# Decoder layer with a routed expert stage: weight addresses ahead of the products, down products two tiles behind the up products

## The chip, the cores and the metric

One core of a Trainium2 chip runs the whole layer in one launch. The metric is the device time of that launch in microseconds, lower is better.

## The reference, cut to what matters

Two sequences of 1024 tokens of width 256 go through self-attention, cross-attention and a feed-forward layer of experts. Only the last matters here: 14 experts, hidden width 512, each token is given to its two likeliest experts, and their outputs are mixed by weight.

```python
x = layernorm(x)                                   # 2048 tokens x 256
top2_p, top2_i = top_k(softmax(x @ gate_w.T), 2)
w = top2_p / top2_p.sum(-1)
hh = gelu(x @ w1[e] + b1[e])                       # for the two experts e of a token
out_e = hh @ w2[e] + b2[e]
result = clip(x + w[:, 0:1] * out_0 + w[:, 1:2] * out_1, -100, 100)
```

## The kernel before, in words

The layer runs in stages: attention (about 0 to 520 us of the span), router (about 520 to 585 us), expert loop (about 588 to 745 us) and the mixing at the end. The router sorts the 4096 token-expert pairs by expert into NX = 45 tiles of 128 rows. Each tile belongs to one expert, and which one is known only on the chip: TE holds the number of each tile's expert, TE6 six of them packed into one integer. All weights lie in SBUF as pairs of float16 parts, high and low (W16).

Each engine has its own list for a tile, and semaphores tie them together.

- GpSimd (POOL) gathers the 128 rows of tile j by an indirect DMA (line 645) into one of two buffers XG, once the transposes of tile j-2 are done. In the same list it then scatters the finished rows of tile j-5 (line 638), once that tile's y_ready has come.
- TensorE (PE) does four things: `turn(c)` transposes a gathered tile (2 matmuls, line 1349; waits for the gather and for xl_ready of tile c-2). `hidden(c)` makes the up products (24 matmuls of 128 columns, line 1369; waits for xl_ready of its tile and act_ready of tile c-2). `give(c)` makes the down products (four pairs of matmuls of 512 and 256 columns, lines 1382 and 1385; waits for hl_ready of its tile and y_ready of tile c-2). `experts(j)`, once in six tiles, loads TE6 and unpacks six expert numbers (lines 1356 and 1357).
- ScalarE (ACT): `turn` copies the transposed tile to float16 (line 807); `hidden` loads the expert's number (line 812), waits for the up products, does a small copy to a scratch tile (line 663), four Gelus of 128 columns (line 820) and the float16 copy of the hidden rows (line 824).
- VectorE (DVE): `turn` makes the low part of the tile (line 1090, it raises xl_ready), `hidden` the low part of the hidden rows (line 1097, it raises hl_ready), `give` loads the expert's number (line 1102) and adds bias and the two halves of the down products (lines 1107 and 1111; the second raises y_ready).

The order in each list is written by hand. On PE: turn(j+1), hidden(j), give(j-1). On ACT: turn(j+1), hidden(j), in a loop of two tiles. On DVE: turn(j+1), hidden(j), give(j-1), in a loop of two tiles. PE's list is written out for all 45 tiles.

The weights of a matmul stand at an address that depends on the expert's number. The up products of a tile use 16 such addresses (4 column blocks, 2 row blocks, high or low part), the down products 4. PE's own instruction stream computes each of them in registers, directly ahead of the first matmul that uses it; the profile shows such a computation as FUSED_REGOPS on the queue PEldq. Line 1370 is the address of the up products, line 1383 that of the down products.

The hidden rows H16 stand in two buffers. ACT's hidden(c) therefore waits for down_done of tile c-2 and, for the two buffers HF of the Gelu, for hl_ready of tile c-2.

Of the kernel before, what the change touches and what calls it, by code (L numbers as in the profile page):

```python
# [6 lines left out]
ACT = mybir.ActivationFunctionType  # L7
BF16 = mybir.dt.bfloat16
F16 = mybir.dt.float16
# [5 lines left out]
P = 128  # L15
EPS = 1e-5
CREDIT = 1
BIG = -1.0e30
UP = 64.0
# [3 lines left out]
def decoder_layer(nc, x, ctx_in, w_down, w_qup, w_kvup, w_proj, w_qkv, b_qkv, w_out, b_out,  # L23
                  gate_w, w1, b1, w2, b2, out):
    B, T, D = x.shape
    S = ctx_in.shape[1]
    E, _, F = w1.shape
# [3 lines left out]
    C = D // P  # L31
    FC = F // P
# [9 lines left out]
    NX = (2 * T * B + E * (P - 1)) // P  # L42
# [13 lines left out]
    with ExitStack() as stack:  # L56
# [8 lines left out]
        def bank(k):  # L65
            return ps[:, k, :]
# [88 lines left out]
        KTBUF = sb("KTBUF", [P, 1, B * H * SP // 2])  # L155
# [64 lines left out]
        PACK = 6  # L220
# [6 lines left out]
        X16 = XN[:, 2:4, :].rearrange("p a d -> p (a d)").bitcast(F16).rearrange("p (a h c t) -> p a h c t", a=2, h=2, c=C)  # L227
        YS = XN[:, 4:6, :]
        HF = XT[:, 0, :].rearrange("p (a f) -> p a f", a=2)
        H16 = XT[:, 1, :].bitcast(F16).rearrange("p (a h f) -> p a h f", a=2, h=2)  # L230

        RET = BIGBUF[:, 0:2 * N * D].rearrange("p (k n d) -> p k n d", k=2, n=N)
        FINAL = BIGBUF[:, 2 * N * D:3 * N * D].rearrange("p (n d) -> p n d", n=N)
# [426 lines left out]
        def _(act):  # L660
# [140 lines left out]
            def turn(u, c):  # L801

                act.wait_ge(e["xg_transposed"], CREDIT + u * 2 + (c + 1))
                if not isinstance(u, int) or u * 2 + c >= 2:

                    act.wait_ge(e["up_done"], CREDIT + u * 2 + (c - 1))
                nc.scalar.activation(X16[:, c % 2, 0, :, :], bank(c % 2)[:, 0:D].rearrange("p (c t) -> p c t", c=C), ACT.Copy,
                                     scale=UP).then_inc(e["xh_ready"], 1)

            def hidden(u, c):  # L810

                ex_ = act.value_load(TE[0:1, bass.ds(u * 2 + c, 1)], min_val=0, max_val=E - 1)
                act.wait_ge(e["up_done"], CREDIT + u * 2 + (c + 1))
                if not isinstance(u, int) or u * 2 + c >= 2:

                    act.wait_ge(e["hl_ready"], CREDIT + u * 2 + (c - 1))
                    act.wait_ge(e["down_done"], CREDIT + u * 2 + (c - 1))
                apart(c % 2)
                for f in range(FC):
                    ins = nc.scalar.activation(HF[:, c % 2, f * P:(f + 1) * P], bank(2 + c % 2)[:, f * P:(f + 1) * P], ACT.Gelu,  # L820
                                               bias=b1T[:, f, bass.ds(ex_, 1)], scale=1.0 / (UP * UP))
                ins.then_inc(e["act_ready"], 1)
                act.wait_ge(e["act_ready"], CREDIT + u * 2 + (c + 1))
                nc.scalar.activation(H16[:, c % 2, 0, :], HF[:, c % 2, :], ACT.Copy, scale=UP).then_inc(e["hh_ready"], 1)  # L824

            act.wait_ge(te_ready, 1)
            turn(0, 0)
            turn(0, 1)
            hidden(0, 0)
            with act.Fori(0, (NX - 3) // 2) as u:  # L830
                for c in (1, 2):
                    turn(u, c + 1)
                    hidden(u, c)
            turn(0, NX - 1)
            hidden(0, NX - 2)
            hidden(0, NX - 1)
            for a in range(2):
                act.wait_ge(ys_stored[a], 16 * ((NX + 1 - a) // 2))
            for g in range(GROUPS):
# [5 lines left out]
        def _(dve):  # L845
# [241 lines left out]
            def turn(u, c):  # L1087

                dve.wait_ge(e["xh_ready"], CREDIT + u * 2 + (c + 1))
                nc.vector.scalar_tensor_tensor(out=X16[:, c % 2, 1, :, :], in0=bank(c % 2)[:, 0:D].rearrange("p (c t) -> p c t", c=C),  # L1090
                                               scalar=UP, in1=X16[:, c % 2, 0, :, :], op0=ALU.mult,
                                               op1=ALU.subtract).then_inc(e["xl_ready"], 1)

            def hidden(u, c):

                dve.wait_ge(e["hh_ready"], CREDIT + u * 2 + (c + 1))
                nc.vector.scalar_tensor_tensor(out=H16[:, c % 2, 1, :], in0=HF[:, c % 2, :], scalar=UP, in1=H16[:, c % 2, 0, :],  # L1097
                                               op0=ALU.mult, op1=ALU.subtract).then_inc(e["hl_ready"], 1)
# [17 lines left out]
            dve.wait_ge(b2_loaded, 16)  # L1116
            turn(0, 0)
            turn(0, 1)
            hidden(0, 0)
            for c in (1, 2):  # L1120
                turn(0, c + 1)
                hidden(0, c)
                give(0, c - 1)
            with dve.Fori(0, (NX - 3) // 2 - 1) as u:
                for c in (3, 4):
                    turn(u, c + 1)
                    hidden(u, c)
                    give(u, c - 1)
            turn(0, NX - 1)
            hidden(0, NX - 2)  # L1130
            give(0, NX - 3)
            hidden(0, NX - 1)
            give(0, NX - 2)
            give(0, NX - 1)

            for g in range(GROUPS):
# [15 lines left out]
        def _(pe):  # L1153
# [197 lines left out]

            PARTS = ((0, 0), (0, 1), (1, 0))

            def experts(j):

                x6 = pe.value_load(TE6[0:1, j // PACK:j // PACK + 1], min_val=0, max_val=E ** PACK - 1)
                return [(x6 // E ** k) % E if k + 1 < PACK else x6 // E ** k for k in range(PACK)]

            def hidden(u, c, ex_):

                pe.wait_ge(e["xl_ready"], CREDIT + u * 2 + (c + 1))
                if not isinstance(u, int) or u * 2 + c >= 2:

                    pe.wait_ge(e["act_ready"], CREDIT + u * 2 + (c - 1))
                for f in range(FC):

                    for k in range(C):
                        for q, (a, b) in enumerate(PARTS):
                            ins = mm(bank(2 + c % 2)[:, f * P:(f + 1) * P],  # L1369
                                     W16[:, bass.ds(ex_, 1), 0, a, k * F + f * P:k * F + (f + 1) * P].rearrange("p e x -> p (e x)"),  # L1370
                                     X16[:, c % 2, b, k, :], start=f == 0 and q == 0 and k == 0,
                                     stop=q == 2 and k == C - 1, skip_group_check=True)
                ins.then_inc(e["up_done"], 1)

            def give(u, c, ex_):

                pe.wait_ge(e["hl_ready"], CREDIT + u * 2 + (c + 1))
                if not isinstance(u, int) or u * 2 + c >= 2:

                    pe.wait_ge(e["y_ready"], CREDIT + u * 2 + (c - 1))  # L1380
                for f in range(FC):
                    mm(bank(4 + c % 2).rearrange("p (h d) -> p h d", h=2), H16[:, c % 2, 0, f * P:(f + 1) * P],  # L1382
                       W16[:, bass.ds(ex_, 1), 1, :, f * D:(f + 1) * D].rearrange("p e h x -> p (e h) x"),
                       start=f == 0, stop=False, skip_group_check=True)
                    ins = mm(bank(4 + c % 2)[:, 0:D], H16[:, c % 2, 1, f * P:(f + 1) * P],  # L1385
                             W16[:, bass.ds(ex_, 1), 1, 0, f * D:(f + 1) * D].rearrange("p e x -> p (e x)"),
                             start=False, stop=f == FC - 1, skip_group_check=True)
                ins.then_inc(e["down_done"], 1)

            pe.wait_ge(te_ready, 1)  # L1390
# [1 line left out]
            turn(0, 0)  # L1392
            turn(0, 1)
            of = experts(0)
            hidden(0, 0, of[0])
            for j in range(1, NX):
                if j + 1 < NX:
                    turn(0, j + 1)
                if j % PACK == 0:
                    last, of = of[-1], experts(j)  # L1400
                hidden(0, j, of[j % PACK])
                give(0, j - 1, of[(j - 1) % PACK] if j % PACK else last)
            give(0, NX - 1, of[(NX - 1) % PACK])

# [26 lines left out]
```

## Time and profile before

| | us |
|---|---|
| median of 3 runs | 783.2 |
| lowest and highest run | 782.68 and 785.73 |
| the profiled execution's own time | 780.39 |
| its span, first to last instruction | 778.6 |

A matmul's duration in a row includes its way through the array, so two that follow one another overlap; in the chain of work, overlap is taken out.

### The profile page before, as it was taken

How to read it: one execution, taken by the hardware profiler on the slowest of the kernel's cores; microseconds unless marked ns; L12 is line 12 of the kernel's file. 1: busy time of each engine (PE TensorE's matmuls, PEld its weight loads, DVE VectorE, ACT ScalarE, POOL GpSimd, SP SyncE). 2: the span in 40 equal slices, each digit the busy share in tenths (PEclk: the TensorE clock that was granted, in tenths of full speed). 3: DMA queues.
4: the chain of work that ended last, by engine and by line, in shares of the span. 5: the costliest groups of instructions: out<-in, count | busy, mean ns of one | idle time of the engine just before them, and what ended most of it. 6: DMA issues, size and time to landing. Idle time of an engine off the chain costs nothing.

```text
span 778.6 us, 14913 instructions
## 1 busy us (share of the span) xinstructions
PE 605.7 (78%) x4866; PEld 355.3 (46%) x4866; DVE 455.3 (58%) x847; ACT 388.5 (50%) x861; POOL 196.3 (25%) x330
## 2 busy tenths in 40 slices
PE   2868988988788988988987966878107999999910
PEld 1443433433343433333346645668105777777700
DVE  2476756757265767676233546645883555555558
ACT  1304545655545555565764627635215666666600
POOL 2210003020020000022431421211004666666422
PEclk9978999999999999999998998985558999999975
DMA  6570000005041000001753272336441222222263
GB/s 207 109 135 2 2 1 1 1 22 102 2 103 21 1 2 2 1 2 49 154 120 50 89 169 89 112 108 211 168 148 55 83 80 79 82 76 79 66 224 120
DMA packets 34107, 60.87 MB, mean 78 GB/s; under 512 B 4996, under 2 KB 23853, under 8 KB 33148
## 3 DMA queue, kind: packets, MB, share of 16 engines
q1 hardware_dynamic: 26144, 42.24, 21.2%
q0 software_dynamic: 4320, 11.80, 4.9%
q10 hardware_dynamic: 3580, 5.96, 2.1%
q8 instruction: 43, 0.70, 0.4%
q14 instruction: 20, 0.16, 0.1%
HBM read 43.21 MB, written 16.38 MB: 77 GB/s over the span
## 4 chain that ended last, share of the span: by engine, by line
PE 59%; DVE 21%; DMA 8%; issue 5%; ACT 3%; POOL 1%; ACTq 1%; SPq 0%; DVEq 0%; POOLq 0%
PE ps L1369 10%; PE ps L1236 9%; PE ps L1275 8%; PE ps L1382 6%; PE ps L1257 6%; DVE nmx L932 5%; PE ps L1303 3%; DMA BIGBUF<-query_parts 3%; DVE nm L932 3%; DVE BIGBUF L1142 3%; PE ps L1385 2%; PE ps L1239 2%; PE ps L1181 2%; DVE BIGBUF L984 2%; PE ps L1260 2%
## 5 line engine op out<-in xcount | busy, mean ns | idle before, releaser
L753 ACT ACTIVATE ARENA<-ps 128x512 f32<-128x512 f32 (+1 forms) x264 | 150.7, 598 | 96.0 <-PE ps L1257 48.0
L932 DVE TENSOR_REDUCE nmx<-ps 128x2 f32<-128x1024 f32 (+3 forms) x108 | 126.1, 1182 | 69.2 <-PE ps L1239 37.0
L1236 PE MATMUL ps<-BIGBUF 96*128 96x512 bf16 (+3 forms) x384 | 103.8, 343 | 26.4 <-DVE nmx L932 8.3
L932 DVE TENSOR_REDUCE nm<-ps 128x12 f32<-128x924 f32 (+4 forms) x76 | 73.9, 986 | 64.3 <-PE ps L1236 32.5
L1257 PE MATMUL ps<-BIGBUF 99*128 99x512 bf16 x288 | 103.6, 388 | 0.3 <-ACT ARENA L753 0.3
L1369 PE MATMUL ps<-XN,BIGBUF 128*128 128x128 f16 x1080 | 82.8, 224 | 0.5 <-DVE XN L1090 0.3
L1275 PE MATMUL ps<-ARENA,XN 128*32 128x512 f32 x432 | 78.0, 614 | 0.5 <-ACT ARENA L753 0.2
L1369 PEld LDWEIGHTS ps<-XN,BIGBUF 128*128 x1080 | 71.8, 98 | 10.0 <-issue 1.5
L623 POOL CAST MP<-nm 128x16 bf16<-128x16 f32 x32 | 8.1, 253 | 265.0 <-DVE scratch L941 140.5
L1236 PEld LDWEIGHTS ps<-BIGBUF 96*128 96x128 bf16 x384 | 37.1, 103 | 79.8 <-DVE nmx L932 22.1
L645 POOL DMA_INDIRECT XN<-by_token,index x45 | 49.1, 1091 | 78.3 <-DVE BIGBUF L984 54.5
L1382 PE MATMUL ps<-BIGBUF,XT 128*128 x180 | 61.3, 381 | 4.3 <-DVE XT L1097 3.7
L1097 DVE SCALAR_TENSOR_TENSOR XT<-XT 128x512 f16<-128x512 f32 x45 | 31.6, 702 | 54.7 <-ACT XT L824 54.7
L753 ACT ACTIVATE STG<-ps 128x512 f32<-128x512 f32 (+1 forms) x88 | 50.7, 598 | 22.5 <-PE ps L1257 14.5
L638 POOL DMA_INDIRECT by_choice<-XN,dest x45 | 44.4, 987 | 46.0 <-DVE XN L1111 46.0
L1239 PE MATMUL ps<-mask_ts,identb 128*128 128x128 bf16 x256 | 52.1, 235 | 0.0
L820 ACT ACTIVATE XT<-ps,b1T 128x128 f32<-128x128 f32 x180 | 51.3, 368 | 0.0
L1257 PEld LDWEIGHTS ps<-BIGBUF 99*128 99x128 bf16 x288 | 27.3, 99 | 47.9 <-ACT ARENA L753 23.7
L1385 PE MATMUL ps<-BIGBUF,XT 128*128 x180 | 49.1, 273 | 0.0
L1275 PE MATMUL ps<-STG,XN 128*32 128x512 f32 x144 | 39.4, 627 | 0.0
L663 ACT COPY scratch_act<-ones_act 128x1 f32<-128x1 f32 x45 | 8.6, 191 | 53.8 <-PE ps L1369 53.6
L1264 PE MATMUL ps<-BIGBUF,KTBUF 99*77 99x128 bf16 x256 | 26.4, 233 | 9.8 <-ACT ARENA L753 5.2
(218 smaller groups left out, 1016.3 us busy)
## 6 DMA issues: line engine op xcount, KB each, us to landing
XN<-in_L_ffn_w_dram SPq DMA_DIRECT2D x14, 512.0 KB, 5.6
query_parts<-BIGBUF SPq DMA_DIRECT2D x16, 384.0 KB, 2.5
BIGBUF<-query_parts SPq DMA_DIRECT2D x8, 768.0 KB, 7.8
BIGBUF<-query_parts SPq DMA_DIRECT2D x8, 512.0 KB, 10.0
STG<-in_L_ffn_w_dram SPq DMA_DIRECT2D x8, 512.0 KB, 4.7
BIGBUF<-in_L_ffn_w_dram SPq DMA_DIRECT2D x6, 512.0 KB, 5.8
X<-in_x_dram SPq DMA_DIRECT2D x4, 512.0 KB, 5.4
BIGBUF<-query_parts SPq DMA_DIRECT2D x8, 256.0 KB, 11.7
```

The lines of the kernel that those rows point to most:

```text
L638: nc.gpsimd.indirect_dma_start(YD, bass.IndirectOffsetOnAxis(dest[:, j:j + 1], 0), YS[:, j % 2, :], None).then_inc(ys_stored[j % 2], 16)
L645: nc.gpsimd.indirect_dma_start(XG[:, j % 2, :], None, XD, bass.IndirectOffsetOnAxis(index[:, j:j + 1], 0)).then_inc(xg_loaded[j % 2], 16)
L753: nc.scalar.activation(PRING[q % RING][0:rows], bank(q % RING_AT)[0:rows], ACT.Exp, scale=SCALE).then_inc(p_ready, 1)
L820: ins = nc.scalar.activation(HF[:, c % 2, f * P:(f + 1) * P], bank(2 + c % 2)[:, f * P:(f + 1) * P], ACT.Gelu, bias=b1T[:, f, bass.ds(ex_, ...
L932: ins = nc.vector.tensor_reduce(dst.rearrange("p (a h) -> p a h", a=width), ps[:, ring_home[o]:ring_home[o] + width, 0:nh * ns].rearrange( ...
L1236: ins = mm(o_[:, a * ns:(a + 1) * ns], QT[0:KQ, c, h, col:col + P], keys, start=a == 0, stop=not diag and a == nh - 1, skip_group_check=True)
L1239: ins = mm(o_[:, (a + 1) * ns - P:(a + 1) * ns], identb[:], mask_ts[:], start=False, stop=a == nh - 1, skip_group_check=True)
L1257: ins = mm(o_, KT[0:KM, b, j * P:(j + 1) * P], QT[0:KM, c, g * HG:(g + 1) * HG, col:col + P], start=True, stop=j < i)
L1275: ins = mm(bank(PV_BANK)[32 * g:32 * g + 32, :], VX[:, b * NT + k, :], PRING[(q + g) % RING], start=k == 0, stop=k == i)
L1369: ins = mm(bank(2 + c % 2)[:, f * P:(f + 1) * P], W16[:, bass.ds(ex_, 1), 0, a, k * F + f * P:k * F + (f + 1) * P].rearrange("p e x -> p ( ...
L1382: mm(bank(4 + c % 2).rearrange("p (h d) -> p h d", h=2), H16[:, c % 2, 0, f * P:(f + 1) * P], W16[:, bass.ds(ex_, 1), 1, :, f * D:(f + 1) ...
L1385: ins = mm(bank(4 + c % 2)[:, 0:D], H16[:, c % 2, 1, f * P:(f + 1) * P], W16[:, bass.ds(ex_, 1), 1, 0, f * D:(f + 1) * D].rearrange("p e x ...
```

## The change

On PE the down products stand two tiles behind the up products: turn(j+1), hidden(j), give(j-2). The addresses of tile j+1's up products are computed in four pieces of four, one behind each of the four pairs of down products of give(j-2); those of tile j's down products stand behind hidden(j). The expert numbers are unpacked three tiles earlier than before, and one list holds all of them. ACT and DVE have their loops written out. DVE's order becomes turn(j+1), give(j-2), hidden(j). H16 has a third buffer, in KTBUF, which the router has left by then; ACT's hidden(c) waits for down_done of tile c-3.

```diff
-        H16 = XT[:, 1, :].bitcast(F16).rearrange("p (a h f) -> p a h f", a=2, h=2)
+        H16 = [piece.bitcast(F16).rearrange("p (h f) -> p h f", h=2)
+               for piece in (XT[:, 1, 0:F], XT[:, 1, F:2 * F], KTBUF[:, 0, 0:F])]
...
                 act.wait_ge(e["up_done"], CREDIT + u * 2 + (c + 1))
-                if not isinstance(u, int) or u * 2 + c >= 2:
+                if c >= 2:
                     act.wait_ge(e["hl_ready"], CREDIT + u * 2 + (c - 1))
-                    act.wait_ge(e["down_done"], CREDIT + u * 2 + (c - 1))
+                if c >= 3:
+                    act.wait_ge(e["down_done"], CREDIT + u * 2 + (c - 2))
...
-            hidden(0, 0)
-            with act.Fori(0, (NX - 3) // 2) as u:
-                for c in (1, 2):
-                    turn(u, c + 1)
-                    hidden(u, c)
-            turn(0, NX - 1)
-            hidden(0, NX - 2)
-            hidden(0, NX - 1)
+            for j in range(NX):
+                if j >= 1 and j + 1 < NX:
+                    turn(0, j + 1)
+                hidden(0, j)
...
-            with dve.Fori(0, (NX - 3) // 2 - 1) as u:
-                for c in (3, 4):
-                    turn(u, c + 1)
-                    hidden(u, c)
-                    give(u, c - 1)
...
+            for j in range(NX + 2):
+                if j >= 1 and j + 1 < NX:
+                    turn(0, j + 1)
+                if j >= 2:
+                    give(0, j - 2)
+                if j < NX:
+                    hidden(0, j)
...
+            def first_weights(ex_, f, k, a):
+                return W16[:, bass.ds(ex_, 1), 0, a, k * F + f * P:k * F + (f + 1) * P].rearrange("p e x -> p (e x)")
+            def locate_first(ex_, f):
+                for k in range(C):
+                    for a in range(2):
+                        pe.lower_ap(first_weights(ex_, f, k, a), for_matmul_weights=True)
+            def locate_second(ex_):
+                for f in range(FC):
+                    pe.lower_ap(second_weights(ex_, f, True))
...
-            def give(u, c, ex_):
+            def give(u, c, ex_, ahead=None):
...
+                    if ahead is not None:
+                        locate_first(ahead, f)
...
             of = experts(0)
-            hidden(0, 0, of[0])
-            for j in range(1, NX):
-                if j + 1 < NX:
+            for f in range(FC):
+                locate_first(of[0], f)
+            for j in range(NX + 2):
+                if j >= 1 and j + 1 < NX:
                     turn(0, j + 1)
-                if j % PACK == 0:
-                    last, of = of[-1], experts(j)
-                hidden(0, j, of[j % PACK])
-                give(0, j - 1, of[(j - 1) % PACK] if j % PACK else last)
-            give(0, NX - 1, of[(NX - 1) % PACK])
+                if j % PACK == PACK // 2 and j + PACK // 2 < NX:
+                    of = of + experts(j + PACK // 2)
+                if j < NX:
+                    hidden(0, j, of[j])
+                    locate_second(of[j])
+                if j >= 2:
+                    give(0, j - 2, of[j - 2], of[j + 1] if j + 1 < NX else None)
+                elif j + 1 < NX:
+                    for f in range(FC):
+                        locate_first(of[j + 1], f)
```

## Rows read from the trace of the kernel before

**Rows 1.** Busy time by engine, expert loop's middle; PE, PEld, DVE, ACT, POOL, clock, DMA.

```profile
610.00:740.00 130.00, 129.29 (x1312) 96.41 (x1311) 73.92 (x155) 82.17 (x269) 76.91 (x75) 1.00 0.25 77
```

**Rows 2.** The chain of work, 646 to 657 us: start, duration, what.

```profile
646.93 1.34 PE ps L1369 x24
648.27 0.31 PE ps L1382
...
649.66 0.22 PE ps L1349 x2
649.88 2.11 PE ps L1369 x24
...
653.68 1.38 PE ps L1369 x24
...
656.79 0.22 PE ps L1369 x4
```

**Rows 3.** Line 1369, 638.9 to 641.5 us: count, shortest/median/longest ns, first and last start.

```profile
L1369 PEldq FUSED_REGOPS  x16: 46/46/144, 639.2 to 641.2; - x16
```

**Rows 4.** Timeline of PE at the loop's start, and of all engines at its end.

```profile
594.94 0.39 PE L1382 MATMUL ps<-BIGBUF,XT 128*128 x1 [2.38 <-DVE XT L1097]
...
599.45 0.72 PE L1369 MATMUL ps<-XN,BIGBUF 128*128 128x128 f16 x10
...
737.13 2.23 PE L1369 MATMUL ps<-XN,BIGBUF 128*128 128x128 f16 x24
...
742.16 0.39 PE L1382 MATMUL ps<-BIGBUF,XT 128*128 x1 [1.33 <-DVE XT L1097]
...
744.94 0.97 POOL L638 DMA_INDIRECT by_choice<-XN,dest  x1 [0.64 <-DVE XN L1111]
```

**Rows 5.** Lines 1382, 1347 and 1356: register steps, waits, loads of TensorE's stream, whole run.

```profile
L1382 PEldq FUSED_REGOPS  x180: 46/46/46, 594.8 to 742.4; - x180
...
L1347 PEldq EVENT_SEMAPHORE  x43: 51/51/51, 589.9 to 733.0; - x43
...
L1356 PEldq TENSOR_LOAD <-TE x8: 296/303/494, 587.0 to 729.6; - x8
L1356 PEldq FUSED_REGOPS  x8: 151/151/165, 587.5 to 729.9; - x8
```

**Rows 6.** Timeline, ACT and DVE, 653 to 656 us: start, duration, what.

```profile
653.30 0.63 ACT L824 ACTIVATE XT<-XT 128x512 f16<-128x512 f32 x1
...
653.84 0.37 ACT L807 ACTIVATE XN<-ps 128x256 f16<-128x256 f32 x1
...
653.97 0.71 DVE L1097 SCALAR_TENSOR_TENSOR XT<-XT 128x512 f16<-128x512 f32 x1 [1.47 <-ACT XT L824]
654.93 0.42 DVE L1107 SCALAR_TENSOR_TENSOR XN<-ps,ARENA 128x256 f32<-128x256 f32 x1 [0.25 <-issue]
...
655.21 1.14 ACT L820 ACTIVATE XT<-ps,b1T 128x128 f32<-128x128 f32 x4
...
655.39 0.42 DVE L1111 SCALAR_TENSOR_TENSOR XN<-ps,XN 128x256 f32<-128x256 f32 x1
...
655.77 0.42 DVE L1090 SCALAR_TENSOR_TENSOR XN<-ps,XN 128x256 f16<-128x256 f32 x1
```

**Rows 7.** Line 1334 (16 matmuls of 14 columns): count, ns, first and last start.

```profile
L1334 PE MATMUL ps<-hotb,onesb x16: 173/173/220, 558.4 to 558.8; 128*128 128x14 bf16 x16
```

**Rows 8.** Timeline of POOL, 649 to 654 us.

```profile
649.38 0.99 POOL L638 DMA_INDIRECT by_choice<-XN,dest  x1 [1.21 <-DVE XN L1111]
650.67 1.12 POOL L645 DMA_INDIRECT XN<-by_token,index  x1 [0.30 <-issue]
652.45 0.99 POOL L638 DMA_INDIRECT by_choice<-XN,dest  x1 [0.66 <-DVE XN L1111]
```

**Rows 9.** Timeline of the first gathers: issue, and the transposes that wait for the data.

```profile
584.23 0.95 POOL L645 DMA_INDIRECT XN<-by_token,index  x1 [0.30 <-issue]
...
586.97 0.69 PE L1349 MATMUL ps<-ident,XN 128*128 128x128 f32 x2 [0.40 <-DMA XN<-by_token,index]
```

More of the change, by code:

```diff
@@ L823, in hidden @@
                 act.wait_ge(e["act_ready"], CREDIT + u * 2 + (c + 1))
-                nc.scalar.activation(H16[:, c % 2, 0, :], HF[:, c % 2, :], ACT.Copy, scale=UP).then_inc(e["hh_ready"], 1)
+                nc.scalar.activation(H16[c % 3][:, 0, :], HF[:, c % 2, :], ACT.Copy, scale=UP).then_inc(e["hh_ready"], 1)
             act.wait_ge(te_ready, 1)
@@ L1096, in hidden @@
                 dve.wait_ge(e["hh_ready"], CREDIT + u * 2 + (c + 1))
-                nc.vector.scalar_tensor_tensor(out=H16[:, c % 2, 1, :], in0=HF[:, c % 2, :], scalar=UP, in1=H16[:, c % 2, 0, :],
+                nc.vector.scalar_tensor_tensor(out=H16[c % 3][:, 1, :], in0=HF[:, c % 2, :], scalar=UP, in1=H16[c % 3][:, 0, :],
                                                op0=ALU.mult, op1=ALU.subtract).then_inc(e["hl_ready"], 1)
@@ L1118, in _ @@
             turn(0, 1)
[L1119 to L1123, printed above, removed]
-            with dve.Fori(0, (NX - 3) // 2 - 1) as u:
-                for c in (3, 4):
-                    turn(u, c + 1)
-                    hidden(u, c)
-                    give(u, c - 1)
[L1129 to L1134, printed above, removed]
+            for j in range(NX + 2):
[5 more added lines that the diff above has]
+                    hidden(0, j)
             for g in range(GROUPS):
@@ L1352, in _, with second_weights @@
             PARTS = ((0, 0), (0, 1), (1, 0))
+            def first_weights(ex_, f, k, a):
+                return W16[:, bass.ds(ex_, 1), 0, a, k * F + f * P:k * F + (f + 1) * P].rearrange("p e x -> p (e x)")
+            def second_weights(ex_, f, both):
+                if both:
+                    return W16[:, bass.ds(ex_, 1), 1, :, f * D:(f + 1) * D].rearrange("p e h x -> p (e h) x")
+                return W16[:, bass.ds(ex_, 1), 1, 0, f * D:(f + 1) * D].rearrange("p e x -> p (e x)")
+            def locate_first(ex_, f):
[5 more added lines that the diff above has]
+                    pe.lower_ap(second_weights(ex_, f, True))
             def experts(j):
@@ L1369, in hidden @@
                             ins = mm(bank(2 + c % 2)[:, f * P:(f + 1) * P],
-                                     W16[:, bass.ds(ex_, 1), 0, a, k * F + f * P:k * F + (f + 1) * P].rearrange("p e x -> p (e x)"),
+                                     first_weights(ex_, f, k, a),
                                      X16[:, c % 2, b, k, :], start=f == 0 and q == 0 and k == 0,
@@ L1381, in give @@
                 for f in range(FC):
-                    mm(bank(4 + c % 2).rearrange("p (h d) -> p h d", h=2), H16[:, c % 2, 0, f * P:(f + 1) * P],
-                       W16[:, bass.ds(ex_, 1), 1, :, f * D:(f + 1) * D].rearrange("p e h x -> p (e h) x"),
+                    mm(bank(4 + c % 2).rearrange("p (h d) -> p h d", h=2), H16[c % 3][:, 0, f * P:(f + 1) * P],
+                       second_weights(ex_, f, True),
                        start=f == 0, stop=False, skip_group_check=True)
-                    ins = mm(bank(4 + c % 2)[:, 0:D], H16[:, c % 2, 1, f * P:(f + 1) * P],
-                             W16[:, bass.ds(ex_, 1), 1, 0, f * D:(f + 1) * D].rearrange("p e x -> p (e x)"),
+                    ins = mm(bank(4 + c % 2)[:, 0:D], H16[c % 3][:, 1, f * P:(f + 1) * P],
+                             second_weights(ex_, f, False),
                              start=False, stop=f == FC - 1, skip_group_check=True)
+                    if ahead is not None:
+                        locate_first(ahead, f)
                 ins.then_inc(e["down_done"], 1)
```

## The prediction

> **What bounds the kernel now.** I read the expert loop first by engine. In its middle PE is busy nearly without a break, at full granted clock, and no other engine is above two thirds [rows 1]. A busy PE is not yet a PE at its peak, so I went on to the chain of work [rows 2]. It runs through PE alone: 24 up products, the down products, two transposes, and again. But the same 24 products take 1.34 us in one tile, 2.11 in the next and 1.38 in the third. Their starts stand 2.95, 3.80 and 3.11 us apart. So a tile can pass in 2.95 us (1.34 + 1.39 from 648.27 to 649.66 + 0.22), and the mean is more. Over the loop, from the fourth up product at 599.45 to the last at 737.13, 41 tiles took 3.36 us each [rows 4].
>
> Two things stretch it. The first is TensorE's own instruction stream. In one tile the 16 address computations started between 639.2 and 641.2, one in 0.13 us, although each ran for only 46 ns [rows 3]; so one costs about 0.084 us beside its own steps. Sixteen make 2.1 us, the length of the slow up products. Fast ones are those whose addresses were worked out ahead, while PE still had down products and transposes to do.
>
> The second sets when the stream may begin: xl_ready, raised by line 1090. In DVE's list this stands behind the low part of an earlier tile's hidden rows and behind that tile's predecessor's `give`. After the up products that ended at 651.99 [rows 2], ACT finished the hidden rows at 653.93, DVE their low part at 654.68, then a gap of 0.25, lines 1107 and 1111, and line 1090 at 656.19 [rows 6]. The next up products but one started at 656.79 [rows 2], and their first address is behind that wait. So the lead gained in one tile is lost in the next.
>
> **The change part by part.** *The sixteen addresses of the up products.* They leave the place ahead of the products and go behind the down pairs of the tile before, four at a time. A pair takes PE 0.35 us (1.39 / 4, rows 2). The trace of before has no four computations side by side. If they stay four instructions, they take 4 x 0.13 = 0.52 us; if two share one instruction, 2 x (0.046 to 0.092 + 0.084), 0.26 to 0.35 us. The name FUSED_REGOPS, and that one such instruction can last 144 or 151 ns [rows 3, 5], say that one can hold more steps than an address needs; I take two to an instruction and 0.30 us, just below a pair. Then the addresses are free behind the down products, and 24 up products go out with nothing between them.
>
> *The four addresses of the down products* go from between the pairs to behind the up products, 0.30 us by the same count. That is covered as long as TensorE's stream is ahead of the array by as much, which it can be: during 24 products at 56 ns each nothing holds it up. If the cover fails, 0.30 us come in place of the 0.13 us of the one address that stands ahead of the first pair today.
>
> *The stream in sum*, for a tile: 4 x 0.30 + 0.30 for addresses, 0.10 to unpack the number (144 less 46 ns, rows 3), 3 waits of 0.051 + 0.084 [rows 5], and a sixth of a load of six numbers (0.303 + 0.151 + twice 0.084, so 0.10): 2.1 us. To that comes the sending of matmuls. Line 1334 sends 16 small ones in 0.4 us [rows 7], 27 ns each at most; 24 of them are 0 to 0.65 us. Together 2.1 to 2.75 us, below PE's 2.95.
>
> *Down products a tile later.* They need hl_ready of a tile that ended two tiles ago, so that wait goes. The wait for y_ready stays where it is. Behind these waits in PE's stream stand the next transposes and up products, so nothing new is held.
>
> *DVE's order.* Line 1090 now follows line 1097 directly: the 0.25 us gap and two operations of 0.46 and 0.42 us (654.68 to 655.77, rows 6) drop out of the path to xl_ready. From the end of one tile's up products to xl_ready of the next but one this is 4.2 - 1.1 = 3.1 us, and PE needs it after two tiles less its own up products, 2 x 2.95 - 1.34 = 4.5. This wait goes from binding to 1.4 us of slack. In return `give` of tile j-2 stands ahead of `hidden` of tile j on DVE: it ends 1.39 + 0.05 + 0.88 = 2.3 us after the up products, ACT's hidden rows are ready after about 2.0 (651.99 to 653.93), so the low part is 0.3 late; two tiles lie between it and its user.
>
> *Loops written out, third buffer.* The branches go; the loads of expert numbers on ACT and DVE stay. ACT is busy for 0.1 x 2 + 1.14 + 0.63 + 0.37 = 2.3 us in a tile [rows 6]; with about 0.75 us of loading that no product covers it would be 3.1, but the load runs while PE makes the up products that ACT waits for anyway. I cost these at nothing. No DMA is added, none changes queue, and SP has no part in the loop.
>
> *POOL.* The scatter of tile j-5 now waits for a y_ready that comes a tile later, and the next gather is queued behind it. From down_done: 0.93 (rows 6, both lines) + 0.30 + 0.99 + 0.30 [rows 8], then from issue to the waiting transposes 586.97 - 584.23 = 2.74 [rows 9], in all 5.3 us. PE comes to those transposes two tiles after that down_done, 5.9 us. It fits with 0.6 us to spare, against about 2 us before. POOL itself needs 1.12 + 0.30 + 0.99 + 0.30 = 2.7 us for a tile [rows 8], under 2.95 too.
>
> *Start and end.* Before the first up products stand 16 addresses, 1.2 us; but the third up products no longer queue behind the first down products, which waited 2.38 us for DVE [rows 4]. I take 0.5 us lost, with -1 and +1.5 as ends. At the end three tiles of down products follow the last up products instead of two, 3 x 1.39 = 4.2 us and a wait for DVE of some 0.3; today the last four pairs wait 1.33 us for DVE and begin 742.16 - 737.13 - 2.11 = 2.9 us after those products [rows 4], and 1.39 more make 4.3. I take 0.2 us lost.
>
> **Sum.** 41 x (3.36 - 2.95) = 16.8 us. The last up products shrink as well, from 2.11 to 1.34 if they are of the slow sort, about 0.7, which start and end give back: 16.8 us in all. The profiled execution took 780.4 us (span 778.6 and 1.8 around it) and would take 763.6. The median of the runs, 783.2, is 2.8 above it; so I predict 766.4 for the runs.
>
> A rule speaks against this. The Trainium skill, "TensorE: Matmul & The Clock Gate", section "Back-to-back issue gap", gives about 81 ns for each matmul of 128 columns in a sustained stream of weight loads and matmuls. By it 24 up products would be 1.94 us whatever is done about addresses, near today's mean, and the sum would be about zero. The trace disagrees: 24 of them passed in 1.34 us, 56 ns each, weight loads included [rows 2]. The sum goes by the rows.
>
> **The rivals.** *The stream takes PE's place (slower).* If every address stays an instruction of its own, a tile's stream is 20 x 0.13 + 0.41 + 0.10 = 3.1 us, plus up to 0.65 for sending the up products, which today hides in the 0.084 us beside each computation and would then stand alone: 3.1 to 3.75. Above 3.36 the kernel is slower. Taken at 3.6 it is 41 x 0.24 = 10 us, 793 us. For it: nothing shows two addresses in one instruction. Against it: the longer instructions of rows 3 and 5. 11 in 100.
>
> *Gathers bind.* The time to landing that I used comes from a quiet queue. At 3.3 us the slack is gone, at 3.8 a tile takes (5.3 + 1.06) / 2 = 3.18 us and only 7.4 us are gained; with POOL's or ACT's own list as the limit (3.1 us) it is 10.7. Time 769 to 776, say 774. For it: POOL's two transfers share a queue and now follow each other closely. Against it: no transposes in rows 2 wait for data. 20 in 100.
>
> *The up products keep their mean pace (no change).* Today that is 3.36 - 1.39 - 0.22 = 1.75 us, 73 ns each. If weight loads and matmuls of 128 columns cannot be fed faster for long, whatever the addresses do, a tile stays at 3.36 and the time at 783 us. Against it stand the two groups at 1.34 and 1.38 us [rows 2]; the window shows none that follow one another directly. 5 in 100. The rule quoted above would be this case.
>
> **How the numbers follow.** The forecast has 64 in 100: tiles of 2.88 (no seam left) to 3.04 us, 762 to 771. With the gathers the range goes to 776, and below to 761 for a start that gains: 761 to 776. A difference of 0.5%, 3.9 us, is about what a measurement of this kernel can tell from none. Faster by more than that: 64 + 20 and 2 of the stream's 11 (3.1 to 3.2 us), 86. Within it: 5 and 2 more of the stream, 7. Slower: 7.
>
> **What would show it.** Right: all groups of 24 up products at 1.34 to 1.45 us in the chain; line 1369 without FUSED_REGOPS, the new lines of the address functions with about 8 of them a tile behind the pairs and 2 behind the up products, longer than 46 ns; starts 2.9 to 3.0 us apart; POOL's wait before line 638 shorter. Wrong: gaps on PE between pairs or ahead of the first (the stream), idle before line 1349 that ends with the gather's DMA (the gathers), or 16 + 4 computations of 46 ns.

## The result and the profile after

The changed kernel takes 776.26 us, the median of six runs (774.47 to 778.84); the kernel before, run beside it, 783.49 (779.62 to 785.73). The ratio is 0.990, its 95% interval 0.9875 to 0.9926. The change gains 7.2 us, where 16.8 were forecast; 776.26 lies just above the range, which ended at 776.

The profiled execution took 777.66 us (span 775.7), only 2.7 us less than that of before (780.39). That difference misleads, because the time ahead of the expert loop is not the same in two executions. The timeline of PE in the kernel after begins its loop, with the first transposes of a gathered tile, and ends it so:

```profile
589.65 0.66 PE L1339 MATMUL ps<-ident,XN 128*128 128x128 f32 x2 [10.92 <-DMA XN<-by_token,index]
...
739.39 0.27 PE L1394 MATMUL ps<-BIGBUF,KTBUF 128*128 x1
```

In the kernel before the first transposes started at 585.91, and the last down product at 743.36. From the first transposes to the start of the last down product that is 157.45 us before and 149.74 after, 7.7 us less, which agrees with the medians. All further readings are of the loop.

The chain of waits of the kernel after, 637 to 653 us (start, duration, what), answers to [rows 2]:

```profile
637.68 3.15 DMA XN<-by_token,index
...
640.87 0.44 PE ps L1339 x2
641.31 0.34 issue
641.65 1.50 PE ps L1378 x24
643.15 0.22 PE ps L1391
...
644.35 0.12 PE ps L1394
...
644.60 0.43 DVE XN L1106
...
645.06 0.44 DVE XN L1110
645.49 0.27 issue
645.76 1.18 POOL by_choice L639
646.94 0.30 issue
647.25 3.61 DMA XN<-by_token,index
...
650.90 0.44 PE ps L1339 x2
651.34 1.34 PE ps L1378 x24
```

Before, the chain ran through PE alone. Now it leaves PE at 644.47, behind the down products (lines 1391 and 1394), goes through DVE's `give` (lines 1106 and 1110), POOL's scatter (line 639) and the gather queued behind it, and is back at the transposes (line 1339) at 650.90. Then it begins again. PE is the bound no longer. The windows of the kernel after say the same in its loop's middle (columns as in [rows 1]):

```profile
612.00:730.00 118.00, 110.34 (x1270) 86.29 (x1268) 66.49 (x150) 81.01 (x261) 80.39 (x75) 1.00 0.28 86
```

PE is busy for 110.34 of 118.00 us, 94%, against 99.5% in [rows 1]: 7.7 us of idle time, about 7 of them new. The line of the transposes, seen from 612 to 736 us, tells what ended most of it:

```profile
its engine sat idle before it (us, times) until:
  DMA XN<-by_token,index: 16.5, 25
```

The 16.5 us count the matmuls' and the weight loads' waiting both, so they are no measure of the loss; the line says who ended it: the gather.

For a tile's account I take the starts of PE's matmuls in each trace, over the 38 tiles of the loop's middle, and their mean in us:

| | wait ahead of transposes | wait ahead of up products | 24 up products | seam to the down products | down products | one tile |
|---|---|---|---|---|---|---|
| before | 0.00 | 0.00 | 1.66 | 0.18 | 1.31 | 3.37 |
| after | 0.21 | 0.10 | 1.34 | 0.00 | 1.30 | 3.17 |

With 0.22 us of transposes the rows add up. (The account goes from start to start; the busy time above counts a matmul's way through the array too, so it shows less idle time than the 37 tiles of 0.30 us that the waits make in that window.) What PE has to do in a tile fell from 3.37 to 2.86 us (0.22 + 1.34 + 1.30). Two waits, 0.30 us a tile, took more than half of that back.

### The profile page after: what moved, and what is told of

It is laid out like the page before. It is cut to its first block, busy times and chain, and to the rows that moved or that the text cites. A ratio compares the mean times of both kernels' runs of the same rounds, so it can differ in the third digit from the quotient of the medians.

```text
span 775.7 us, 14196 instructions
## 1 busy us (share of the span) xinstructions
PE 592.6 (76%) x4866; PEld 349.9 (45%) x4866; DVE 451.3 (58%) x846; ACT 389.8 (50%) x860; POOL 198.7 (26%) x330
## 4 chain that ended last, share of the span: by engine, by line
PE 50%; DVE 21%; DMA 15%; issue 6%; POOL 3%; ACT 3%; SPq 1%; ACTq 1%; DVEq 0%; POOLq 0%
PE ps L1226 9%; PE ps L1265 8%; PE ps L1247 6%; DMA XN<-by_token,index 5%; DVE nmx L931 5%; PE ps L1378 5%; PE ps L1293 3%; DMA BIGBUF<-query_parts 3%; DVE nm L931 3%; PE ps L1391 3%; DVE BIGBUF L1132 3%; PE ps L1229 2%; DMA BIGBUF<-in_L_ffn_w_dram 2%; PE ps L1171 2%; PE ps L1250 2%
## 5 line engine op out<-in xcount | busy, mean ns | idle before, releaser
L1378 PE MATMUL ps<-XN,BIGBUF 128*128 128x128 f16 x1080 | 70.4, 224 | 4.9 <-DVE XN L1089 2.9
L1378 PEld LDWEIGHTS ps<-XN,BIGBUF 128*128 x1080 | 66.1, 100 | 7.3 <-DVE XN L1089 3.5
L639 POOL DMA_INDIRECT by_choice<-XN,dest x45 | 52.2, 1160 | 41.1 <-DVE XN L1110 40.5
L646 POOL DMA_INDIRECT XN<-by_token,index x45 | 43.8, 973 | 71.9 <-DVE BIGBUF L983 52.6
L1106 DVE SCALAR_TENSOR_TENSOR XN<-ps,ARENA 128x256 f32<-128x256 f32 x45 | 19.1, 425 | 59.6 <-PE ps L1394 52.5
L1391 PE MATMUL ps<-BIGBUF,XT 128*128 x120 | 40.9, 382 | 0.0
L1394 PE MATMUL ps<-BIGBUF,XT 128*128 x120 | 32.8, 274 | 0.0
L1339 PE MATMUL ps<-ident,XN 128*128 128x128 f32 x90 | 18.8, 293 | 18.2 <-DMA XN<-by_token,index 17.7
```

The lines of the kernel that those rows point to most:

```text
L639: nc.gpsimd.indirect_dma_start(YD, bass.IndirectOffsetOnAxis(dest[:, j:j + 1], 0), YS[:, j % 2, :], None).then_inc(ys_stored[j % 2], 16)
L646: nc.gpsimd.indirect_dma_start(XG[:, j % 2, :], None, XD, bass.IndirectOffsetOnAxis(index[:, j:j + 1], 0)).then_inc(xg_loaded[j % 2], 16)
L1378: ins = mm(bank(2 + c % 2)[:, f * P:(f + 1) * P], first_weights(ex_, f, k, a), X16[:, c % 2, b, k, :], start=f == 0 and q == 0 and k == 0, ...
L1391: mm(bank(4 + c % 2).rearrange("p (h d) -> p h d", h=2), H16[c % 3][:, 0, f * P:(f + 1) * P], second_weights(ex_, f, True), start=f == 0, ...
L1394: ins = mm(bank(4 + c % 2)[:, 0:D], H16[c % 3][:, 1, f * P:(f + 1) * P], second_weights(ex_, f, False), start=False, stop=f == FC - 1, ski ...
```

## The experiments

Each kernel is the changed one with one edit, if nothing else is said. Three explanations of the missing gain stood against one another: the loop over POOL's list, in which a gather stands behind a scatter that waits for y_ready; gathers that land late by themselves; and the load of six expert numbers, which stops TensorE's stream. For the gain itself two readings had to be told apart: addresses ahead of the products, and the wait for xl_ready lifted by DVE's order and the greater distance.

### The scatter one tile later: scatter6

```diff
-            AFTER = 5
+            AFTER = 6
```

In POOL's list the scatter of tile j-6 instead of j-5 stands behind the gather of tile j. Before a gather stands then a scatter whose y_ready came a tile earlier.

> Edit: the changed kernel, with the scatter of tile j-6 instead of j-5 queued behind the gather of tile j on POOL. Theory A (a loop of three tiles binds: end of a tile's down products, y_ready, its scatter, the gather queued behind that scatter, landing, transposes): the gathers leave the loop, start about 0.5 us after the transposes that free their buffer instead of about 1.5 us behind a scatter's start, PE's idle time ahead of the transposes falls from 0.21 us a tile to under 0.05, the period from 3.17 to 2.95 us (what is left is the load of six expert numbers), and the time from 776 to about 768 us. Rival C (a gather simply lands late under load, wherever it is queued): landings stay up to 4 us, idle time and period stay, 776 us. Rival D (the scatter, a tile later, now holds DVE at ys_stored): line 1106 waits for by_choice and the period is above 3.17, 778 us or more.

Measured: 765.9 us beside 785.88 of the kernel before on the same chip, ratio 0.9735 (0.9691 to 0.9778). The chain of waits, 642 to 650 us:

```profile
642.10 0.22 PE ps L1339 x2
642.32 1.34 PE ps L1378 x24
...
644.96 0.22 PE ps L1339 x2
...
647.82 0.22 PE ps L1339 x2
```

It stays on PE again, one tile after the other, 2.86 us apart. The wait ahead of the transposes fell from 0.21 to 0.00 us a tile, and a tile takes 2.88. POOL's timeline in this kernel shows why:

```profile
642.59 0.97 POOL L646 DMA_INDIRECT XN<-by_token,index  x1 [0.68 <-PE ps L1339]
643.87 0.99 POOL L639 DMA_INDIRECT by_choice<-XN,dest  x1 [0.31 <-issue]
```

and for comparison the same list in the kernel after:

```profile
643.40 0.97 POOL L646 DMA_INDIRECT XN<-by_token,index  x1 [0.30 <-issue]
645.76 1.18 POOL L639 DMA_INDIRECT by_choice<-XN,dest  x1 [1.38 <-DVE XN L1110]
```

In the kernel after the scatter waits for DVE and the gather only for POOL's list, which the scatter holds. With the scatter a tile later it is ready when POOL comes to it, and the gather waits for what it needs, the transposes that free its buffer; the next gather follows 2.86 us later, at 645.45, and lands in time.

Gathers that are late by themselves are not the cause. The landing semaphores of the traces give the time from a gather's issue to its landing; as a mean of 34 gathers (tiles 8 to 41) it is 3.14 us in the kernel before, 3.05 in the kernel after and 3.07 in scatter6. What moved is the issue: 0.75 us behind the start of the last transpose that frees the buffer in the kernel before, 2.70 in the kernel after, 0.55 in scatter6. From issue to the transposes that use the rows there were 5.9, 3.5 and 5.1 us. So the order of the list is the cause.

### The load of the expert numbers behind the up products: load_behind

```diff
-                if j % PACK == PACK // 2 and j + PACK // 2 < NX:
-                    of = of + experts(j + PACK // 2)
                 if j < NX:
                     hidden(0, j, of[j])
                     locate_second(of[j])
+                if j % PACK == PACK // 2 and j + PACK // 2 < NX:
+                    of = of + experts(j + PACK // 2)
```

> Edit: the changed kernel, with the load and unpacking of six expert numbers behind the up products instead of ahead of them. Theory B (TensorE's instruction stream is late because of that load): the idle time ahead of the up products of every sixth tile (0.33 to 0.76 us, 3.2 us in sum) goes, the idle time ahead of the transposes stays near 0.2 us a tile if it has a cause of its own; period 3.17 to about 3.08, time 773 us. Theory A alone (the loop over POOL): the loop's length is the same for the tiles without a load, and what a load gave as delay comes back partly as idle time ahead of the transposes: between 773 and 776 us.

Measured: 773.42 us beside 785.88, 0.9842 (0.9813 to 0.9871). The wait ahead of the up products fell from 0.10 to 0.03 us a tile. That ahead of the transposes stayed at 0.16, and they still wait for gathers, from 612 to 729 us:

```profile
  DMA XN<-by_token,index: 14.6, 32
```

So the load is a cost of its own, 0.07 us a tile as a mean. It comes in each sixth tile, and there it is 0.3 to half a microsecond: in the chain of the kernel after such a tile shows as "0.34 issue" at 641.31, with 0.78 us from the transposes' start at 640.87 to that of the up products, where the tile at 650.90 shows 0.44.

### Both edits: both

> Both edits. Theory A with B: nothing is left between PE's products, period 2.86 to 2.90 us, 41 x 0.29 = 12 us less than the changed kernel, 764 us. Rival C: only the load's 3.2 us go, 773 us.

Measured: 765.28 us beside 785.88, 0.974 (0.9704 to 0.9776); a tile takes 2.91 us, the waits are 0.00 and 0.01. That is scatter6 over again. Once the gather is in time, PE has work queued while the stream loads, and most of the load is covered wherever it stands (0.02 us a tile in scatter6). The two losses were not independent: a wait in TensorE's stream, here the one for the gather, takes away the lead that would cover the load behind it. (That it is the wait which does so is read from these kernels and was not tried by itself.)

### Addresses ahead, but down products one tile behind: ahead_only

```diff
-            for j in range(NX + 2):
+            for j in range(NX + 1):
...
-                if j >= 2:
-                    give(0, j - 2, of[j - 2], of[j + 1] if j + 1 < NX else None)
+                if j >= 1:
+                    give(0, j - 1, of[j - 1], of[j + 1] if j + 1 < NX else None)
```

DVE's list is the same as before: turn(j+1), hidden(j), give(j-1).

> Edit: the changed kernel with the down products one tile behind the up products again and DVE's order turn, hidden, give as in the kernel before; the addresses ahead, the written-out loops, the third buffer and the place of the load stay. Theory A: the loop over POOL has a tile more of room (y_ready comes a tile earlier), so the idle time ahead of the transposes goes; the low part of the hidden rows is ready 2.75 us after the up products and PE wants it after 2.86, so that wait is just hidden; xl_ready is 4.2 us after the up products against 4.4: period 2.95 to 3.05 us, 767 to 771 us, faster than the changed kernel. Rival E (the second tile of distance is needed, because of hl_ready or xl_ready): idle time ahead of the down products or of the up products, period 3.2 us or more, 777 us or more.

Measured: 771.87 us beside 785.88, 0.9828 (0.9799 to 0.9856). This part of the change alone is better than the whole. The up products take 1.34 us in every tile, as in the whole change; the wait ahead of the transposes is 0.03, because y_ready comes a tile earlier and POOL's loop has a tile more of room. What is left over 2.86 us is the load (0.10 a tile) and down products of 1.35. The gather is in time here, and yet the load is not covered: in 32 of 38 tiles the down products start less than 0.35 us behind the end of line 1096, which raises hl_ready, where in scatter6 1.9 us or more lie between. So another wait of the same stream seems to take the lead. Its chain has a tile with the load at 660.74:

```profile
660.42 0.32 PE ps L1339 x2
660.74 0.38 issue
661.12 1.50 PE ps L1378 x24
```

### The kernel before once more: before_again

It is the kernel before without an edit, profiled again.

> The kernel before, unchanged, for a second profile of it. In the five profiles of changed kernels the transposes of the first tile start at 589 to 591 us, in the one of before at 585.9. If that is how one execution differs from another, this one starts them at 588 us or later and the loop takes the same 157.6 us from there to its last down products; if the changed kernels are really slower ahead of the loop, it starts them at 586 again.

Measured: 789.73 us for one execution (span 788.0). A tile took 3.37 us, to 0.01 the same as in the first trace, and the loop 158.95 us, 1.5 more than in the first. But the loop began at 593.60:

```profile
593.60 0.66 PE L1349 MATMUL ps<-ident,XN 128*128 128x128 f32 x2 [10.86 <-DMA XN<-by_token,index]
...
752.55 0.27 PE L1385 MATMUL ps<-BIGBUF,XT 128*128 x1
```

That is 7.7 us later than in the first trace, more than the whole change brings, with the same code. In the other kernels of this study it began between 586.8 and 592.8. It lies ahead of the expert loop and goes with the granted clock there: 0.86 as a mean of the first 100 us and 0.95 of the next 100, where the first trace has 0.91 and 0.98. Why the clock differs between two executions of the same code stays open. It is why a profiled execution says little about a span, and about a loop enough for differences well above 1.5 us.

### Loops written out, nothing else: written_out

It is the kernel before, with the lists of ACT and DVE written out in their old order:

```diff
-            with act.Fori(0, (NX - 3) // 2) as u:
-                for c in (1, 2):
-                    turn(u, c + 1)
-                    hidden(u, c)
...
+            for j in range(NX):
+                if j >= 1 and j + 1 < NX:
+                    turn(0, j + 1)
+                hidden(0, j)
...
+            for j in range(NX + 1):
+                if j >= 1 and j + 1 < NX:
+                    turn(0, j + 1)
+                if j < NX:
+                    hidden(0, j)
+                if j >= 1:
+                    give(0, j - 1)
```

> Edit: the kernel before with ACT's and DVE's loops written out and nothing else. All theories: the branches hang on no path that binds for long (0.25 us ahead of line 1090 in every second tile), period 3.3 to 3.37, no change to 3 us faster. If the written-out lists cost something in the stage ahead of the loop, the first transposes start 3 us later and the kernel is up to 3 us slower.

Measured: 782.38 us beside 785.15, 0.9968 (0.9945 to 0.9991): 0.3%, 2.5 us, which the prediction had at nothing. The up products take 1.60 us instead of 1.66, a tile 3.32. Their three paces stay, in the chain from 648 to 657 us:

```profile
648.67 1.34 PE ps L1356 x24
...
651.73 2.05 PE ps L1356 x24
...
655.47 1.40 PE ps L1356 x24
```

### The greater distance without the addresses: lag_only

The down products stand two tiles behind, with the changed order on DVE, but each address is again computed where it is first used:

```diff
-                    if ahead is not None:
-                        locate_first(ahead, f)
...
-            for f in range(FC):
-                locate_first(of[0], f)
...
-                    locate_second(of[j])
...
-                elif j + 1 < NX:
-                    for f in range(FC):
-                        locate_first(of[j + 1], f)
```

> Edit: the changed kernel without any address ahead: each is computed where the first matmul needs it, as before; the two tiles of distance, DVE's order and the loops stay. Theory of the stream (one address costs 0.13 us of TensorE's stream): up products take 1.9 to 2.1 us in most tiles, period 3.2 to 3.3 us, 780 us, so most of the gain of the change is the addresses. Theory F (what was bound was the wait for xl_ready, and the distance alone lifts it): period near 3.1 to 3.17 as in the changed kernel, 776 us.

Measured: 791.3 us beside 785.15, 1.0066 (1.0034 to 1.0098). It is slower than before, and slower than either reading expected; a tile takes 3.49 us. The chain, 653 to 670 us:

```profile
653.83 1.34 PE ps L1378 x24
...
656.82 1.86 PE ps L1378 x24
...
660.41 2.09 PE ps L1378 x24
...
664.20 1.34 PE ps L1378 x24
...
667.19 2.10 PE ps L1378 x24
```

The up products are as slow as before, 1.65 us as a mean, and groups of 1.34 us still take turns with groups of 1.9 to 2.1. Whether the wait for xl_ready is gone is seen from DVE's line 1089, which raises it, and from the address computations that stand behind the wait. DVE's timeline, and line 1378 in the two stretches 655 to 657.5 and 659.3 to 661 us:

```profile
655.15 0.42 DVE L1089 SCALAR_TENSOR_TENSOR XN<-ps,XN 128x256 f16<-128x256 f32 x1
658.14 0.42 DVE L1089 SCALAR_TENSOR_TENSOR XN<-ps,XN 128x256 f16<-128x256 f32 x1
```

```profile
L1378 PEldq FUSED_REGOPS  x9: 46/46/108, 656.2 to 657.4; - x9
...
L1378 PEldq FUSED_REGOPS  x6: 46/46/156, 660.1 to 660.9; - x6
```

xl_ready is up at 655.57 and 658.56, and the computations start 0.6 and 1.5 us later: the stream comes to the wait when it is long over. In the kernel before line 1090 ended at 656.19 [rows 6], and the computations of the up products at 656.79 start with it (line 1369, 655.5 to 656.7 us):

```profile
L1369 PEldq FUSED_REGOPS  x3: 46/46/152, 656.2 to 656.6; - x3
```

Over the 38 tiles of the loop's middle the same holds. In the kernel before the long groups of up products are those that begin closest behind xl_ready: under 0.5 us behind it they take 1.72 to 2.02 us from first to last start, over 0.75 us behind it 1.28 to 1.46. In lag_only none begins closer than 0.79 us, short and long groups are there all the same, and so is the mean. So the second thing that stretches a tile by the prediction decides in the kernel before which tile is the long one, but it is lifted here and the mean does not change: TensorE's stream sets it by itself. The distance and DVE's order alone buy nothing, and they open POOL's loop and the load's stall (0.08 and 0.05 us a tile).

### POOL's loop made tighter: scatter4

```diff
-            AFTER = 5
+            AFTER = 4
```

> Edit: the changed kernel with the scatter of tile j-4 instead of j-5 behind the gather of tile j. Theory A: the loop over POOL now closes after two tiles instead of three, with the same length (0.22 + 1.34 + 1.30 for PE, 1.19 to y_ready, 0.28, 1.18 for the scatter, 0.30, about 3.1 to landing: 8.9 us), so the period is 8.9 / 2 = 4.45 us, and the time 776 + 41 x 1.28 = 828 us. Rival C (late landings for a reason of their own): period near 3.2, 776 us.

Measured: 866.29 us, one execution. The direction is that of the loop, the size more: a tile takes 5.27 us, where the loop's own sum gave 4.45; 1.59 of it pass ahead of the transposes. The transposes' line, 612 to 820 us, and the windows of the same kernel:

```profile
  DMA XN<-by_token,index: 127.6, 40
```

```profile
612.00:815.00 203.00, 145.06 (x1292) 115.05 (x1292) 69.52 (x153) 84.62 (x266) 83.31 (x78) 0.82 0.17 51
```

PE idles, and the granted clock is 0.82 as a mean of this stretch, where it was 1.00 in [rows 1] and in the kernel after. The chain shows the two levels: up products at half the pace, then down products that fall back to the old one.

```profile
657.67 0.50 PE ps L1339 x2
658.16 2.56 PE ps L1378 x24
660.72 0.43 PE ps L1391
...
661.73 0.22 PE ps L1391
```

From 658.1 to 660.7 us the granted clock was 0.50, which is the level of 1.2 GHz, after PE had stood idle for 2.8 us ahead of the transposes. Up products take 1.90 us and down products 1.48 as a mean, against 1.34 and 1.30. These 0.74 us lengthen one turn of the loop, which is two tiles here, so they are 0.37 of the 0.82 us a tile that the loop's sum had missed. The other half is of another kind: as a mean of tiles 10 to 39 a gather's rows have landed 0.85 us before their transposes start, because PE is still at the tile before, and 0.85 us a turn are 0.4 a tile.

### One tile of distance with the later scatter: ahead_scatter6

It is ahead_only with `AFTER = 6` and the load behind the up products, an attempt to have the best of the single parts.

> Edit: addresses ahead with the down products one tile behind (as in ahead_only), the scatter of tile j-6 behind the gather of tile j, and the load of expert numbers behind the up products. If the two tiles of distance are worth something once POOL's loop is out of the way, this is slower than the same kernel with two tiles (765.3 us against 785.9 of before, ratio 0.974): hl_ready comes 2.75 us after the up products and is wanted after 2.86, so small gaps in the down products stay as in ahead_only (1.35 against 1.30 us) and the period is 2.93 to 2.98, ratio about 0.977. If the distance is worth nothing, period 2.88 to 2.91, ratio 0.974.

Measured: 775.04 us beside 785.45, 0.9849 (0.9823 to 0.9876): no better than ahead_only, and not the 0.977 that was expected. Its profiled execution was the longest of its five runs (782.9 us), so the trace shows the trouble larger than the median has it. The chain, 648 to 655 us:

```profile
648.20 3.43 DMA by_choice<-XN,dest
...
651.83 0.44 DVE XN L1106
...
652.29 0.42 DVE XN L1110
...
652.73 0.32 DVE XN L1089
...
653.10 1.51 PE ps L1378 x24
```

The finished rows YS have two buffers. A scatter that is issued a tile later frees its buffer later, and now DVE waits for it at line 1106, 20 times and 16.5 us in all from 612 to 745 us, where in ahead_only it was once and 0.2 us from 612 to 735. Behind that in DVE's list stands line 1089, which raises xl_ready, and behind that PE's up products. In the order of two tiles' distance the same later scatter is harmless, because `give`, which needs the buffer, itself comes a tile later there. The two parts are to be chosen together: with one tile of distance the scatter of j-5 fits, with two that of j-6.

## Why the prediction was wrong

**Right: what the stream does.** All groups of up products are at 1.34 us and the seam is gone, in the kernel after as in scatter6 and ahead_only. A tile's own work is 2.86 us; 2.95 was forecast, with 2.88 as the end of "no seam left". The new lines of the kernel after, whole run (count, shortest/median/longest ns), answer to [rows 3, 5]:

```profile
L1356 PEldq FUSED_REGOPS  x390: 42/74/161, 591.6 to 733.0; - x195
...
L1361 PEldq FUSED_REGOPS  x90: 74/74/79, 593.5 to 734.2; - x90
...
L1365 PEldq TENSOR_LOAD <-TE x8: 297/322/529, 590.8 to 717.3; - x8
```

480 instructions for 45 tiles of 20 addresses, 10.7 a tile, a median of 74 ns instead of 46: nearly all addresses share one in pairs, as taken. With that the slower rival, in which the stream takes PE's place, fell. So did the one without change: 24 products pass in 1.34 us, 56 ns each, in every tile, with transposes and down products between the groups; so the 81 ns that the Trainium skill gives for a sustained stream ("TensorE: Matmul & The Clock Gate", section "Back-to-back issue gap") do not hold here. (The sum of that slower rival counts one 0.10 us where the forecast's has two, the unpacking and the load; nothing hangs on it.)

**Wrong: POOL, "It fits with 0.6 us to spare".** This is the step that failed. Its sum from down_done to the transposes was 5.3 us, against a room of 5.9. In the chain above the same way takes 6.4 us (644.47 to 650.90). That turn has a late landing; as a mean of tiles 10 to 39 it is 6.1 us, and every large term of the sum was too small:

| from down_done to the transposes, us | forecast | turn shown | mean |
|---|---|---|---|
| DVE, to y_ready | 0.93 | 1.02 | 1.23 |
| to the scatter | 0.30 | 0.27 | 0.29 |
| scatter on POOL | 0.99 | 1.18 | 1.18 |
| to the gather | 0.30 | 0.30 | 0.30 |
| landing and start of the transposes | 2.74 | 3.65 | 3.07 |

The 0.93 held DVE's two lines and not the way from PE to them; the 2.74 came from one early, quiet gather [rows 9]. The room was mis-sized too: two tiles at 2.86 are 5.7 us. So the wait was not 0.6 us short of binding but 0.4 us past it, and then the loop over POOL sets the pace: the late gather delays the transposes, they the down products, and these the next scatter. In the chain it closes from the gather at 637.68 to the one at 647.25, 9.57 us for three tiles. As a mean of tiles 10 to 39 a turn is 9.4 us, 3.14 a tile (the 38 tiles of the account gave 3.17): the 6.1, then 0.37 in which rows that have landed wait for PE, and 2.97 of PE's work with the load's stall. By the means alone it would be 6.1 + 2.86 = 8.9 us, 2.98 a tile. That the rest comes from unequal turns is argued, not shown: landings spread from 2.65 to 3.98 us, a late one holds up all that is behind it, and an early one is not saved up.

The rival "gathers bind" named the right wait at 20 in 100, and its 3.18 us a tile lie close to the measured 3.17. That closeness is luck. It took a landing of 3.8 us, which hardly any gather had, and it divided the way from down_done to the transposes by two tiles; a turn of the loop is three tiles and holds PE's own tile too, so with its own numbers it comes to (6.36 + 2.95) / 3 = 3.10. It deserved more than 20, and this could be read ahead: in the trace of before the gathers of the loop landed after 3.14 us as a mean of 34, and 2.71 to 3.80, so that 0.6 us to spare was less than the spread of one term.

**Wrong in size: the load of six numbers.** It was counted in the stream's sum alone (0.10 us a tile), below PE's time and so free. The stall ahead of the up products is 0.10 us a tile, of which load_behind takes away 0.07: with the stream's lead gone, most of the load is paid. load_behind and scatter6 remove it in two ways.

**Wrong reading, without a price: xl_ready as the second thing that stretches.** It decides which tile is long in the kernel before, but lag_only lifts it and gains nothing; the stream alone set the mean. **Loops written out** were taken at nothing and bring 0.3%.

**The sum.** Measured tiles of 3.17 instead of 2.95 us, 41 times 0.22, are 9.0 us; with them the forecast of 766.4 becomes 775.4, against 776.26 measured. Start and end were about right: in scatter6 the loop is 20.6 us shorter than before (157.45 to 136.86), and 41 tiles at 3.37 less 2.88 make 20.1. With the scatter one tile later the kernel takes 765.9 us, nearly the 766.4 of the forecast, but that is luck in part: its tiles are 2.88 us and not 2.95, and the kernel before ran at 785.88 beside it, not at 783.2. By its ratio it would be 762.7 us beside the 783.49 above.

## What to carry to other kernels

When a stage of a software pipeline moves a tile later, go round every loop that passes through it, POOL's list included: add up its steps at the durations of a busy stretch and hold the sum against the tiles of room it has after the change, not before. An in-order queue hands the wait of one transfer to the next, so a distance in it has to move along with the products (here one number, worth 1.7% of the kernel). The best version found is the whole change with the scatter of tile j-6: 765.9 us, 0.9735 of the kernel before; with the load behind the up products as well it is the same within the noise.

## What the runs showed that was not expected

- Address computations cost PE nothing in scatter6, where its stream is ahead (24 up products in 1.34 us, no seam, 2.88 us a tile), and two addresses share an instruction of 74 ns. Where a wait on a semaphore in the same stream ends late, what stands behind it shows (0.34 us at 641.31 for the load).
- The scatter takes 1.18 us on POOL in the kernel after (mean of 38 from 612 to 730 us) and 0.99 in the kernel before; in scatter6 1.03. Why it grows is open: in the kernel before it waits for DVE too, and a gather follows 0.30 us behind it [rows 8].
- A gather lands 2.65 to 3.98 us after its issue (kernel after, tiles 10 to 39), with the same mean of about 3.1 us in the kernel before and in scatter6. What a landing depends on stays open.
- One number in POOL's list moves the kernel from 765.9 (j-6) over 776.3 (j-5) to 866 us (j-4), and at the last the granted clock falls as well.
